# First small attention of an eight-layer kernel: pair clips, four score banks, two transpose banks

## The chip, the cores and the metric

One core of one Trainium2 chip runs the whole program as one launch. The metric is device time in microseconds, the median of several runs; smaller is better.

## The reference, cut to what matters

Eight layers follow one another, each added to its input: a small attention, a mixture of experts, a wide attention, the mixture again, a second small attention, a gated layer, a linear attention, the gated layer again. The input has 8 sequences of 512 rows of 128. The change lies in the first layer alone:

```python
CLAMP = 10000.0                       # 16 heads of 8 columns
scores = jnp.einsum('bhqd,bhkd->bhqk', qh, kh) * scale
scores = jnp.clip(jnp.nan_to_num(scores, nan=-1000000000.0), -CLAMP, CLAMP)
decay = jnp.exp(-LAMBDA_DECAY * TIME_STEP * jnp.abs(idx[:, None] - idx[None, :]))
scores = scores * decay[None, None, :, :]
scores = jnp.clip(jnp.nan_to_num(scores, nan=-1000000000.0), -CLAMP, CLAMP)
attn = jax.nn.softmax(scores, axis=-1)
out = jnp.einsum('bhqk,bhkd->bhqd', attn, vh)
```

A decay is at most 1, so the kernel clips once, ahead of the decay.

## The kernel before, in words

`attend_small` (line 357) serves both small attentions; `decay=True` is the first. Its 128 heads (8 sequences of 16) are worked in 32 groups of four, `HG = 4`; `n` counts the groups, `j` the heads of a group. A head has four query blocks `qb` of 128 rows against 512 keys, and, once it is transposed, four key blocks `kb`.

For one head, with the lines:

- TensorE, `scores` (454 to 459): four products of 96 rows (the parts of a split fp32 product) into two PSUM banks in turn, 0 and 1. Score `qb` waits until the clip two blocks before has read the bank.
- VectorE, `clip` (560 to 563): a 128x512 clip out of PSUM into `clipped`, one for each block.
- VectorE, `head` (565 to 594): the product with a strip of decays and its row maximum in one instruction (584), `clipped` to `logits`; the clip of the next block stands ahead of the product of this one, and across heads of a group that of the next head's block 0 ahead of the last product. Then `neg_top` (594), the negated maxima, releases ScalarE.
- ScalarE, `exps` (529 to 535): four exponentials, `logits` to `e`.
- TensorE, `transposes` (461 to 472): for each `kb` four 128x128 transposes of `e` into one of four banks, 2 to 5. They wait for all four exponentials of their head and for the copy of the head before out of the same bank.
- ScalarE, `copies` (519 to 527): four copies of such banks into `eT`.
- TensorE, `product` (474 to 484): the values times `eT` into bank 6. ScalarE's `copy_out` (537), TensorE's `turn` (486, bank 7) and VectorE's `finish` (603) end a group.

The order on each engine is written out by hand, in steps of one head. In step `j` TensorE (495 to 513) has the scores of head `j` and the transposes of the head two before it in turns: scores 0 and 1, transposes 0 and 1, scores 2, transposes 2, scores 3, transposes 3; then, in steps 2 and 3, half of the value products of the group before each, and in step 1 the turn. ScalarE (543 to 551) has the copies of head `j-2`, then the exponentials of head `j`. VectorE has the clips and products of head `j`. `clipped` holds the four blocks of one head, `logits` two heads, `e` one group, `eT` two groups. SyncE (413 to 446) loads the next group's queries and keys once the scores of the group before last are issued, and stores the results.

Of the kernel before, what the change touches and what calls it, by code (L numbers as in the profile page):

```python
# [20 lines left out]
ALU = mybir.AluOpType  # L21
# [6 lines left out]
P = 128  # L28
B, S, DM = 8, 512, 128
TB = S // P  # L30
# [44 lines left out]
def settle(eng, sem):  # L75

    eng.sem_inc(sem, 1)
# [279 lines left out]
def attend_small(nc, g, name, decay):  # L357
# [11 lines left out]
    with Phase(nc, name) as ph:  # L369
# [25 lines left out]
        stored = [ph.sem(f"stored{r}") for r in range(2)]  # L395
        S_BANK, TR_BANK, PV_BANK, OT_BANK = 0, 2, 6, 7
        on_dve = () if decay else (3,)
        strip_loaded = [] if decay else [ph.sem(f"strip_loaded{j}") for j in range(HG)]

        with nc.Block() as block:  # L400
# [52 lines left out]
            def _(pe):  # L453
                def scores(n, r, j, blocks):
                    for qb in blocks:

                        wait(pe, s_read, 16 * (n - 1) + 4 * j + qb - 1)
                        pe.matmul(g.ps[:, S_BANK + qb % 2, :], q4[r][0:KROWS, j, qb * P:(qb + 1) * P],  # L458
                                  k4[r][0:KROWS, j, :], start=True, stop=True).then_inc(s_ready, 1)

                def transposes(n, j, blocks):

                    pe.wait_ge(exp_done, 16 * (n - 1) + 4 * j + 4)
                    for kb in blocks:

                        wait(pe, tr_read[kb], 4 * (n - 1) + j)
                        for qb in range(TB):
                            bank = g.ps[:, TR_BANK + kb, qb * P:(qb + 1) * P]
                            block = e[:, j, qb, kb * P:(kb + 1) * P]

                            ins = pe.transpose(bank, block, g.ident[:] if decay else g.flip[:])  # L471
                        ins.then_inc(tr_ready, 1)
# [22 lines left out]
                def step(st):  # L495
# [3 lines left out]
                    for j in range(HG):  # L499

                        k, jt = (0, j - 2) if j >= 2 else (1, j + 2)
                        for blocks, turned in (((0, 1), (0, 1)), ((2,), (2,)), ((3,), (3,))):
                            if now:
                                scores(st.n(0), st.slot(0, 2), j, blocks)
                            if st.has(k):
                                transposes(st.n(k), jt, turned)
# [11 lines left out]
            def _(act):  # L518
                def copies(n, r, j):
                    for kb in range(TB):  # L520
# [3 lines left out]
                        if kb == 0 and j == 0:  # L524

                            wait(act, pv_done, n - 2)
                        act.activation(eT[r][:, j, kb, :], g.ps[:, TR_BANK + kb, :], ACT.Copy).then_inc(tr_read[kb], 1)  # L527

# [27 lines left out]
            def _(dve):  # L556
                if decay:
                    dve.wait_ge(decay_loaded, 16)

                def clip(n, j, qb):  # L560
                    dve.wait_ge(s_ready, 16 * (n - 1) + 4 * j + qb + 1)
                    dve.tensor_scalar(clipped[:, qb, :], g.ps[:, S_BANK + qb % 2, :], -CLAMP, CLAMP,  # L562
                                      ALU.max, ALU.min).then_inc(clip_done, 1)

                def head(n, r, j):
# [4 lines left out]
                    for qb in range(TB):  # L570
                        k = 16 * (n - 1) + 4 * j + qb + 1
                        cols = slice(STRIP0 - qb * P, STRIP0 - qb * P + S)
                        if decay:

                            dve.wait_ge(clip_done, k)
                            if qb + 1 < TB:
                                clip(n, j, qb + 1)
                            elif j + 1 < HG:

                                dve.wait_ge(logits_done, k - 3)  # L580
                                clip(n, j + 1, 0)
                            else:
                                settle(dve, dve_settled)
                            dve.tensor_tensor_reduce(logits[:, j % 2, qb, :], clipped[:, qb, :], decay_strip[:, cols],  # L584
# [11 lines left out]
                def copies(n, r, j):  # L596
                    for kb in on_dve:
                        dve.wait_ge(tr_ready, 16 * (n - 1) + 4 * j + kb + 1)
                        if j == 0:
                            wait(dve, pv_done, n - 2)  # L600
                        dve.tensor_copy(eT[r][:, j, kb, :], g.ps[:, TR_BANK + kb, :]).then_inc(tr_read[kb], 1)

# [1554 lines left out]
```

## Time and profile before

| | us |
|---|---|
| median of 3 runs | 4711.83 |
| lowest, highest | 4689.07, 4715.18 |
| profiled execution, its own time | 4683.12 |
| its span in the trace | 4681.6 |
| VectorE, TensorE, ScalarE busy in it | 3580.2, 3904.4, 2683.5 |

In the rows, PE is TensorE's products and PEld its weight loads, DVE VectorE, ACT ScalarE; `at_a_` names the tiles of both small attentions. An instruction's duration is from its start to its end; where the next starts before that end, the step from start to start is shorter than the duration. In a row of the timeline that stands for several instructions (x8), the duration goes from the start of the first to the end of the last.

### The profile page before, as it was taken

The page shows a single profiled execution, that of the slowest core. Times are in us where ns is not written, and L with a number is a line of the kernel's source. Part 1 is how long each engine was busy: PE and PEld are TensorE (multiplying, and loading weights), DVE is VectorE, ACT ScalarE, POOL GpSimd, SP SyncE. Part 2 cuts the span into 40 slices and gives each one's busy share as a digit, 9 for nine tenths or more (in the row PEclk, how much of TensorE's full clock was granted, in tenths as well). Part 3 has the DMA queues.
Part 4 walks back from the last instruction along what each step waited for, and adds up shares of the span by engine and source line. Part 5 has one row for each costly group of instructions (what it writes and reads, how often), then busy time and mean ns, then how long its engine had stood idle before and what let it go on. Part 6 is the DMA issues. An engine that isn't in the chain of part 4 may idle for free. (4 is left out here: it accounts for less than half of the span.)

```text
span 4681.6 us, 63326 instructions
## 1 busy us (share of the span) xinstructions
PE 3904.4 (83%) x20360; PEld 2496.8 (53%) x20360; DVE 3580.2 (76%) x7876; ACT 2683.5 (57%) x4798; POOL 879.1 (19%) x416
## 2 busy tenths in 40 slices
PE   4888887699995999999999839999569999657645
PEld 2555554588883455555555428888446666432214
DVE  3999997688885777777777478888558888579986
ACT  2888887455552556665556525555259999321202
POOL 0000000000001455655556500000000000025430
PEclk8999999899996999999999969999789999887767
DMA  6222221200004566666666220000153332100000
GB/s 177 33 37 34 36 34 27 84 33 33 26 23 73 83 91 92 87 91 87 92 90 87 40 92 32 17 33 32 43 153 60 60 60 39 26 17 7 5 26 24
DMA packets 247066, 259.02 MB, mean 55 GB/s; under 512 B 91567, under 2 KB 164719, under 8 KB 244564
## 3 DMA queue, kind: packets, MB, share of 16 engines
q1 hardware_dynamic: 246740, 254.97, 29.9%
q8 instruction: 168, 2.75, 0.3%
q14 instruction: 158, 1.29, 0.1%
HBM read 108.86 MB, written 44.34 MB: 33 GB/s over the span
## 5 line engine op out<-in xcount | busy, mean ns | idle before, releaser
L1027 DVE TENSOR_REDUCE at_b_top<-ps 128x1 f32<-128x512 f32 x1024 | 659.9, 678 | 326.2 <-PE ps L812 324.6
L941 ACT ACTIVATE at_b_e<-ps 128x512 f32<-128x512 f32 x1024 | 578.6, 598 | 464.0 <-PE ps L818 451.1
L534 ACT ACTIVATE at_a_e<-at_a_logits,at_a_neg_top 128x512 f32<-128x512 f32 x1024 | 656.1, 715 | 154.9 <-DVE at_a_neg_top L594 153.5
L716 POOL TENSOR_TENSOR at_b_e_pair<-at_b_e 128x1024 f32<-128x1024 f32 x256 | 601.2, 2379 | 550.2 <-PE ps L840 483.0
L458 PE MATMUL ps<-at_a_k,at_a_q 96*128 96x512 f32 x1024 | 476.2, 490 | 184.2 <-DVE at_a_clipped L562 118.4
L1812 ACT ACTIVATE moe_gate<-ps 128x512 f32<-128x512 f32 x512 | 306.0, 598 | 446.2 <-PE ps L1723 441.3
L812 PE MATMUL ps<-at_b_k,at_b_q 96*128 96x512 f32 x1024 | 494.7, 486 | 30.2 <-DMA at_b_k<-at_b_k_hi 26.8
L1918 DVE TENSOR_TENSOR moe_h<-moe_gate,ps 128x512 f32<-128x512 f32 x512 | 351.4, 686 | 200.2 <-ACT moe_gate L1812 181.8
L527 ACT ACTIVATE at_a_eT<-ps 128x512 f32<-128x512 f32 x896 | 461.0, 588 | 0.7 <-PE ps L471 0.4
L818 PE MATMUL ps<-at_b_q,at_b_k 98*128 98x512 f32 x1024 | 428.1, 419 | 19.2 <-ACT at_b_e L941 18.7
L1721 PE MATMUL ps<-moe_x_hi,moe_w_hi 128*128 128x512 f32 x1024 | 407.7, 398 | 19.6 <-DVE moe_h L1918 19.5
L590 DVE CUSTOM_DVE_ANT_0 at_a_logits<-ps,at_a_strip 128x512 f32<-128x512 f32 x512 | 340.5, 688 | 107.2 <-issue 32.5
L1723 PE MATMUL ps<-moe_x_lo,moe_w_hi 128*128 128x512 f32 x1024 | 400.3, 391 | 0.0
L1722 PE MATMUL ps<-moe_x_hi,moe_w_lo 128*128 128x512 f32 x1024 | 400.1, 391 | 0.0
L458 PEld LDWEIGHTS ps<-at_a_k,at_a_q 96*128 96x128 f32 x1024 | 184.6, 190 | 396.5 <-DVE at_a_clipped L562 208.6
L562 DVE TENSOR_SCALAR at_a_clipped<-ps 128x512 f32<-128x512 f32 x512 | 351.3, 686 | 38.8 <-PE ps L458 37.7
L1924 DVE TENSOR_TENSOR moe_h_lo<-moe_h,moe_h_hi 128x512 fp32r<-128x512 f32 x512 | 350.0, 684 | 0.0
L584 DVE CUSTOM_DVE_ANT_0 at_a_logits<-at_a_clipped,at_a_decay_strip 128x512 f32<-128x512 f32 x512 | 345.9, 680 | 0.0
L812 PEld LDWEIGHTS ps<-at_b_k,at_b_q 96*128 96x128 f32 x1024 | 197.0, 192 | 250.4 <-issue 112.5
L1818 ACT ACTIVATE moe_h_hi<-moe_h 128x512 fp32r<-128x512 f32 x512 | 319.6, 624 | 5.9 <-DVE moe_h L1918 5.9
L471 PE MATMUL ps<-ident,at_a_e 128*128 128x128 f32 x2048 | 287.9, 273 | 2.3 <-ACT at_a_eT L527 2.3
L471 PE MATMUL ps<-flip,at_a_e 128*128 128x128 f32 x2048 | 287.5, 273 | 0.2
(293 smaller groups left out, 6743.0 us busy)
## 6 DMA issues: line engine op xcount, KB each, us to landing
at_b_q<-at_b_q_hi SPq DMA_DIRECT2D x128, 256.0 KB, 5.5
at_b_k<-at_b_k_hi SPq DMA_DIRECT2D x128, 256.0 KB, 6.4
moe_cw<-comb_dram SPq DMA_DIRECT2D x16, 1792.0 KB, 6.5
v<-in_a_va SPq DMA_DIRECT2D x64, 256.0 KB, 3.5
at_a_v<-v SPq DMA_DIRECT2D x64, 256.0 KB, 6.5
at_b_q<-at_b_q_lo SPq DMA_DIRECT2D x64, 256.0 KB, 6.9
at_b_k<-at_b_k_lo SPq DMA_DIRECT2D x64, 256.0 KB, 6.9
moe_stage<-in_moe_w SPq DMA_DIRECT2D x16, 768.0 KB, 4.6
```

Of the source, the lines that this page charges most:

```text
L458: pe.matmul(g.ps[:, S_BANK + qb % 2, :], q4[r][0:KROWS, j, qb * P:(qb + 1) * P], k4[r][0:KROWS, j, :], start=True, stop=True).then_inc(s_r ...
L471: ins = pe.transpose(bank, block, g.ident[:] if decay else g.flip[:])
L527: act.activation(eT[r][:, j, kb, :], g.ps[:, TR_BANK + kb, :], ACT.Copy).then_inc(tr_read[kb], 1)
L534: act.activation(e[:, j, qb, :], logits[:, j % 2, qb, :], ACT.Exp, bias=neg_top[:, j % 2, qb:qb + 1]).then_inc(exp_done, 1)
L716: pool.tensor_tensor(e_pair[:, j, :, :], e[r][:, j, 0:2, :], e[r][:, j, 2:4, :], ALU.add).then_inc(pair_done, 1)
L812: pe.matmul(g.ps[:, bank, :], q4[r][0:KROWS, j, qb * P:(qb + 1) * P], k4[r][0:KROWS, j, :], start=True, stop=True).then_inc(s_ready, 1)
L818: pe.matmul(g.ps[:, ST_BANK + kb % 2, :], k4[r][0:KROWS + 2, j, kb * P:(kb + 1) * P], q4[r][0:KROWS + 2, j, :], start=True, stop=True).the ...
L941: act.activation(e[r][:, j, b, :], g.ps[:, ST_BANK + b % 2, :], ACT.Exp).then_inc(exp_done, 1)
L1027: dve.tensor_reduce(top[:, t, j, qb:qb + 1], g.ps[:, bank, :], AX_X, ALU.max).then_inc(max_done, 1)
L1721: pe.matmul(bank, w_hi[:, w0, cols], hi, start=start, stop=False)
L1722: pe.matmul(bank, w_lo[:, w0, cols], hi, start=False, stop=False)
L1723: return pe.matmul(bank, w_hi[:, w0, cols], lo, start=False, stop=stop)
```

## The change

The first small attention gets four score banks (0 to 3) and two transpose banks (4 and 5, `kb % 2`). A clip takes two blocks, 128x1024, in one instruction. TensorE's order in a step becomes scores 0 and 1, transposes 0 and 1, scores 2 and 3, transposes 2 and 3. Scores of a pair wait for the clip of the same pair of the head before; transposes 2 and 3 wait for the copies 0 and 1 of their own head, transposes 0 and 1 for the copies 2 and 3 of the head before. On VectorE a head is now: clip of pair 1, products 0 and 1, clip of the next head's pair 0, products 2 and 3 (in the last head of a group without that clip, which comes first in the next group). A clip waits for the products that read its part of `clipped`; the `settle` in this branch is gone. The second small attention keeps its banks, order and waits.

```diff
--- before.py
+++ after.py
@@ -393,7 +393,11 @@
         pv_done, o_copied, oT_ready, recip_done, o_done = (
             ph.sem(k) for k in ("pv_done", "o_copied", "oT_ready", "recip_done", "o_done"))
         stored = [ph.sem(f"stored{r}") for r in range(2)]
-        S_BANK, TR_BANK, PV_BANK, OT_BANK = 0, 2, 6, 7
+        S_BANK, PV_BANK, OT_BANK = 0, 6, 7
+
+        def tr_bank(kb):
+
+            return 4 + kb % 2 if decay else 2 + kb
         on_dve = () if decay else (3,)
         strip_loaded = [] if decay else [ph.sem(f"strip_loaded{j}") for j in range(HG)]
 
@@ -453,9 +457,12 @@
             def _(pe):
                 def scores(n, r, j, blocks):
                     for qb in blocks:
-
-                        wait(pe, s_read, 16 * (n - 1) + 4 * j + qb - 1)
-                        pe.matmul(g.ps[:, S_BANK + qb % 2, :], q4[r][0:KROWS, j, qb * P:(qb + 1) * P],
+                        if decay:
+
+                            wait(pe, clip_done, 2 * (4 * (n - 1) + j - 1) + qb // 2 + 1)
+                        else:
+                            wait(pe, s_read, 16 * (n - 1) + 4 * j + qb - 1)
+                        pe.matmul(g.ps[:, S_BANK + (qb if decay else qb % 2), :], q4[r][0:KROWS, j, qb * P:(qb + 1) * P],
                                   k4[r][0:KROWS, j, :], start=True, stop=True).then_inc(s_ready, 1)
 
                 def transposes(n, j, blocks):
@@ -463,9 +470,14 @@
                     pe.wait_ge(exp_done, 16 * (n - 1) + 4 * j + 4)
                     for kb in blocks:
 
-                        wait(pe, tr_read[kb], 4 * (n - 1) + j)
+                        if not decay:
+                            wait(pe, tr_read[kb], 4 * (n - 1) + j)
+                        elif kb >= 2:
+                            pe.wait_ge(tr_read[kb - 2], 4 * (n - 1) + j + 1)
+                        else:
+                            wait(pe, tr_read[kb + 2], 4 * (n - 1) + j)
                         for qb in range(TB):
-                            bank = g.ps[:, TR_BANK + kb, qb * P:(qb + 1) * P]
+                            bank = g.ps[:, tr_bank(kb), qb * P:(qb + 1) * P]
                             block = e[:, j, qb, kb * P:(kb + 1) * P]
 
                             ins = pe.transpose(bank, block, g.ident[:] if decay else g.flip[:])
@@ -499,7 +511,8 @@
                     for j in range(HG):
 
                         k, jt = (0, j - 2) if j >= 2 else (1, j + 2)
-                        for blocks, turned in (((0, 1), (0, 1)), ((2,), (2,)), ((3,), (3,))):
+                        for blocks, turned in (((0, 1), (0, 1)), ((2, 3), (2, 3)), ((), ())) if decay else (
+                                ((0, 1), (0, 1)), ((2,), (2,)), ((3,), (3,))):
                             if now:
                                 scores(st.n(0), st.slot(0, 2), j, blocks)
                             if st.has(k):
@@ -524,7 +537,7 @@
                         if kb == 0 and j == 0:
 
                             wait(act, pv_done, n - 2)
-                        act.activation(eT[r][:, j, kb, :], g.ps[:, TR_BANK + kb, :], ACT.Copy).then_inc(tr_read[kb], 1)
+                        act.activation(eT[r][:, j, kb, :], g.ps[:, tr_bank(kb), :], ACT.Copy).then_inc(tr_read[kb], 1)
 
                 def exps(n, j):
                     act.wait_ge(top_done, 4 * (n - 1) + j + 1)
@@ -557,10 +570,12 @@
                 if decay:
                     dve.wait_ge(decay_loaded, 16)
 
-                def clip(n, j, qb):
-                    dve.wait_ge(s_ready, 16 * (n - 1) + 4 * j + qb + 1)
-                    dve.tensor_scalar(clipped[:, qb, :], g.ps[:, S_BANK + qb % 2, :], -CLAMP, CLAMP,
-                                      ALU.max, ALU.min).then_inc(clip_done, 1)
+                def clip(n, j, pair):
+
+                    dve.wait_ge(s_ready, 16 * (n - 1) + 4 * j + 2 * pair + 2)
+                    wait(dve, logits_done, 16 * (n - 1) + 4 * j + 2 * pair - 2)
+                    dve.tensor_scalar(clipped[:, 2 * pair:2 * pair + 2, :], g.ps[:, S_BANK + 2 * pair:S_BANK + 2 * pair + 2, :],
+                                      -CLAMP, CLAMP, ALU.max, ALU.min).then_inc(clip_done, 1)
 
                 def head(n, r, j):
 
@@ -571,16 +586,12 @@
                         k = 16 * (n - 1) + 4 * j + qb + 1
                         cols = slice(STRIP0 - qb * P, STRIP0 - qb * P + S)
                         if decay:
-
-                            dve.wait_ge(clip_done, k)
-                            if qb + 1 < TB:
-                                clip(n, j, qb + 1)
-                            elif j + 1 < HG:
-
-                                dve.wait_ge(logits_done, k - 3)
+                            if qb == 0:
+                                clip(n, j, 1)
+                            elif qb == 2 and j + 1 < HG:
                                 clip(n, j + 1, 0)
-                            else:
-                                settle(dve, dve_settled)
+
+                            dve.wait_ge(clip_done, 2 * (4 * (n - 1) + j) + qb // 2 + 1)
                             dve.tensor_tensor_reduce(logits[:, j % 2, qb, :], clipped[:, qb, :], decay_strip[:, cols],
                                                      1.0, -3e38, ALU.mult, ALU.max, top[:, j % 2, qb:qb + 1]
                                                      ).then_inc(logits_done, 1)
@@ -598,7 +609,7 @@
                         dve.wait_ge(tr_ready, 16 * (n - 1) + 4 * j + kb + 1)
                         if j == 0:
                             wait(dve, pv_done, n - 2)
-                        dve.tensor_copy(eT[r][:, j, kb, :], g.ps[:, TR_BANK + kb, :]).then_inc(tr_read[kb], 1)
+                        dve.tensor_copy(eT[r][:, j, kb, :], g.ps[:, tr_bank(kb), :]).then_inc(tr_read[kb], 1)
 
                 def finish(st):
```

## Rows read from the trace of the kernel before

**Rows 1.** Page, part 1: busy us (share of the span) xinstructions.

```profile
PE 3904.4 (83%) x20360; PEld 2496.8 (53%) x20360; DVE 3580.2 (76%) x7876; ACT 2683.5 (57%) x4798; POOL 879.1 (19%) x416
```

**Rows 2.** PE, PEld, DVE, ACT, POOL busy us (x), granted clock, DMA share, GB/s.

```profile
112.00:130.00 18.00, 12.77 (x36) 7.84 (x37) 14.88 (x37) 6.61 (x12) 0.00 (x0) 0.53 0.33 42
...
250.00:370.00 120.00, 99.27 (x661) 63.34 (x661) 116.48 (x305) 103.69 (x186) 0.00 (x0) 1.00 0.24 33
```

**Rows 3.** Groups, 130 to 795 us: xcount, busy us, mean ns, idle before.

```profile
L562 DVE TENSOR_SCALAR at_a_clipped<-ps 128x512 f32<-128x512 f32 x500 | 343.1, 686 | 13.2 <-PE ps L458 12.1
...
L527 ACT ACTIVATE at_a_eT<-ps 128x512 f32<-128x512 f32 x501 | 253.9, 583 | 0.0
...
L594 DVE TENSOR_SCALAR at_a_neg_top<-at_a_top 128x4 f32<-128x4 f32 x125 | 21.3, 170 | 4.3
```

**Rows 4.** Waits, 130 to 795 us: total us, times, longest.

```profile
DVE at_a_clipped L562 <- PE ps L458: 12.1, 31, 0.4
```

**Rows 5.** Timeline around 400 us: start us, us, engine, line, form, wait.

```profile
399.96 1.04 PE L471 MATMUL ps<-ident,at_a_e 128*128 128x128 f32 x8
...
400.84 0.50 PE L458 MATMUL ps<-at_a_k,at_a_q 96*128 96x512 f32 x1
...
401.17 0.60 PE L471 MATMUL ps<-ident,at_a_e 128*128 128x128 f32 x4
...
401.53 0.69 DVE L562 TENSOR_SCALAR at_a_clipped<-ps 128x512 f32<-128x512 f32 x1
401.63 2.56 ACT L534 ACTIVATE at_a_e<-at_a_logits,at_a_neg_top 128x512 f32<-128x512 f32 x4 [0.58 <-DVE at_a_neg_top L594]
402.14 0.68 DVE L584 CUSTOM_DVE_ANT_0 at_a_logits<-at_a_clipped,at_a_decay_strip 128x512 f32<-128x512 f32 x1
...
402.75 0.69 DVE L562 TENSOR_SCALAR at_a_clipped<-ps 128x512 f32<-128x512 f32 x1
...
403.15 1.92 PE L481 MATMUL ps<-at_a_eT,at_a_v 128*32 128x512 f32 x16
...
404.10 2.03 ACT L527 ACTIVATE at_a_eT<-ps 128x512 f32<-128x512 f32 x4
...
405.00 0.74 PE L458 MATMUL ps<-at_a_k,at_a_q 96*128 96x512 f32 x2
...
405.64 0.69 DVE L562 TENSOR_SCALAR at_a_clipped<-ps 128x512 f32<-128x512 f32 x1 [0.39 <-PE ps L458]
406.25 0.68 DVE L584 CUSTOM_DVE_ANT_0 at_a_logits<-at_a_clipped,at_a_decay_strip 128x512 f32<-128x512 f32 x1
...
406.97 0.17 DVE L594 TENSOR_SCALAR at_a_neg_top<-at_a_top 128x4 f32<-128x4 f32 x1
...
407.18 2.56 ACT L534 ACTIVATE at_a_e<-at_a_logits,at_a_neg_top 128x512 f32<-128x512 f32 x4 [1.05 <-DVE at_a_neg_top L594]
```

**Rows 6.** Timeline, the end of the stage.

```profile
798.17 2.03 ACT L527 ACTIVATE at_a_eT<-ps 128x512 f32<-128x512 f32 x4
...
798.88 2.09 PE L471 MATMUL ps<-ident,at_a_e 128*128 128x128 f32 x16 [2.32 <-ACT at_a_eT L527]
```

**Rows 7.** Timeline, the start of the stage, lower clock.

```profile
114.11 1.22 PE L458 MATMUL ps<-at_a_k,at_a_q 96*128 96x512 f32 x2 [25.70 <-DMA at_a_k<-k_hi]
115.02 1.42 DVE L562 TENSOR_SCALAR at_a_clipped<-ps 128x512 f32<-128x512 f32 x2 [25.55 <-PE ps L458]
...
124.54 1.91 PE L471 MATMUL ps<-ident,at_a_e 128*128 128x128 f32 x8
...
126.10 0.78 PE L458 MATMUL ps<-at_a_k,at_a_q 96*128 96x512 f32 x1
```

**Rows 8.** Timeline, the layer behind, lower clock and full clock.

```profile
819.93 1.92 PE L1510 MATMUL ps<-out_a_oT,out_a_w 128*128 128x512 f32 x2
...
823.05 1.02 PE L1510 MATMUL ps<-out_a_oT,out_a_w 128*128 128x512 f32 x2
```

**Rows 9.** Timeline, TensorE alone, linear attention.

```profile
4287.62 2.08 PE L1221 MATMUL ps<-lin_coef,lin_from_m 128*128 128x512 f32 x2 [4.04 <-DVE lin_coef L1382]
...
4292.90 1.12 PE L1227 MATMUL ps<-lin_coef,lin_from_m 128*128 128x512 f32 x2
```

## The prediction

> **What bounds the kernel now.** I read the page's busy table, then busy time by stretch, the instruction groups and the waits of the stage, then the timeline of a few heads. VectorE and TensorE share the bound over the whole program [rows 1], but an average over eight layers says nothing of this one. The change touches only the branch `decay=True`, the first small attention, from 112 to some 810 us; for the second (`decay=False`) the banks, the order and the waits come out as they were, so its cost is nothing, and no cover is needed. In the stretch shown VectorE is busy 116.5 of 120 us, TensorE 99, ScalarE 104, at a granted clock of 1.00 [rows 2]. VectorE is the bound. Its groups say why: a head (128x512 scores times four blocks) has four clips and four products with the strip; 125 heads fell into 665 us [rows 3], so 5.32 us a head and 21.28 us a group of four, 681 us for the 32 groups. VectorE's only sizeable wait is 12.1 us in 31 pieces, one a group: the first clip of head 3 waits for its scores [rows 4]; in the timeline it is the 0.39 us ahead of 405.64, behind the value products of 403.15 [rows 5].
>
> What the reader is to take from the timeline is where the others stand. TensorE transposes head j-2 before ScalarE has got to its copies: all 16 transposes of head 0 are issued by 403.15, and the first copy starts at 404.10, straight behind the exponentials of head 1 [rows 5]. Four transpose banks are what permits that. It is the slack that the change gives away.
>
> **The change, part by part.**
>
> *Clips.* Eight VectorE instructions a head become six. A clip and the instruction behind it follow in 0.61 us (401.53, 402.14, 402.75 [rows 5]). 512 elements a partition take 686 ns where 4 take 170 [rows 3], so another 512 cost 0.52 and a pair 0.61 + 0.52 = 1.13 us to the next instruction; at least 2 x 0.52 = 1.04, at most two single ones, 1.22. I take 1.13. Two clips at 1.13 for four at 0.61 save 0.18 us a head.
>
> *The new wait on `logits_done`.* Clip pair 0 of the next head overwrites what the second product has just read, so it starts when that has ended, 0.72 instead of 0.61 behind it (406.25, 406.97 [rows 5]): 0.11 us on three heads of four. Queued behind it are that head's last two products. The other pair's wait is met by the one ahead of `neg_top`. Leaving out `settle` costs and gives nothing on a busy engine; DMA issues are not touched, and both queues' waits only come later than now, with more time for each load.
>
> *Four score banks, two transpose banks.* TensorE's step j becomes: scores 0,1 of head j; transposes 0,1 of head j-2; scores 2,3 of j; transposes 2,3 of j-2; in steps 2 and 3 the value products (1.85 us to the next score, 403.15 to 405.00 [rows 5]); in step 1 the turn, four transposes. Transposes 2,3 now wait for ScalarE's copies 0,1 **of the same head**. ScalarE runs in the order exponentials of j-1, copies of j-2, and the exponentials wait for VectorE to end head j-1. VectorE has clip pair 0 of head j ahead of its last two products of head j-1, and that clip needs scores 0,1 of head j. The scores 0,1 of head j+1 stand on TensorE behind transposes 2,3 of j-2. So there is a ring that closes once a head, and its length is a lower bound of the period however many score banks there are. Link by link, from start to start:
> - scores 0 to the clip of both: a second score 0.24 behind the first (0.74 less 0.50), and 0.64 from a score's start to VectorE's (405.00 to 405.64) [rows 5]: 0.88
> - clip pair to product 2: 1.13; product 2 to 3: 0.61
> - product 3 through `neg_top` to the first exponential (406.25, 407.18 [rows 5]): 0.93
> - four exponentials to the first copy (401.63, 404.10 [rows 5]): 2.47
> - first copy to the transpose that waits for it (798.17, 798.88, at the stage's end, where this very wait exists [rows 6]): 0.71
> - eight transposes to the next score: 0.88 (399.96, 400.84 [rows 5]); the second four wait for copy 1, 0.48 behind copy 0 (2.03 for four [rows 5] less 0.58 for one [rows 3], by three) where four transposes take 0.44: 0.92
>
> Sum 7.65 us, against 5.32 now. From step 1 to 2 the turn adds half of 0.88: 8.09. From 2 to 3 the products add 1.85: 9.50.
>
> At the group's end head 3 has no such clip inside it, so the ring opens once. From scores of head 3 at 0: exponentials of head 2 at 3.55, copies of head 1 at 6.02, its transposes 2,3 at 6.73, products, scores 0,1 of the next head 0 at 9.50. TensorE then goes through 0.24 + 0.33 (400.84 to 401.17 [rows 5]), 0.88 of transposes and a further 0.88 to the clip of scores 2,3: 11.83. VectorE: clip 12.96, product 13.57, end of it 14.29, clip of head 1, 15.42, products, exponentials of head 0 at 16.96. From these to head 2's scores 2.47 + 0.71 + 0.92 + 0.44: 21.50. Then 9.50 more: **31.00 us a group** in place of 21.28, if TensorE stays at its present rate. ScalarE (4.5 us of work a head) and VectorE (some 5.1) both have room in it. 32 x 9.72 = 311 us.
>
> *TensorE's clock.* The ring leaves TensorE idle for 4.5 to 5.6 us three times a group: it ends scores 2,3 about 2.2 us after scores 0 and waits for the copy until 6.7. Now it does not idle that long, and the stage is at 1.00. The stage's fill, at a mean of 0.53 [rows 2], shows the lower level, 1.2 GHz: 1.22 us for two scores where one takes 0.78, 0.91 from a score's start to its clip, and 1.56 from eight transposes to the score (124.54, 126.10) [rows 7]. A four-pass product of 512 columns takes two times as long there (1.92 for two at 819.93, 1.02 at 823.05 [rows 8]). In the linear attention an idle stretch of 4.04 us was followed by a pair in 2.08 us that takes 1.12 us 5.3 us later [rows 9]. I take from this that each of the three idle stretches brings the clock down for 5.3 us of work. On the ring: transposes 0.64 (1.56 less 0.92) three times, the turn 0.34, the first score behind it 0.47 (0.91 + 0.44 less 0.88), and the products another 1.85 twice, which end at about 5.3 us, so that what follows them is at the full clock again or nearly (0.2 in all for that). Together 6.6: **37.6 us a group**. 32 x (37.6 - 21.28) = 523 us.
>
> *Sum.* The profiled execution took 4683.1 us with a span of 4681.6, so 5206 on that scale. The median of the three runs is 4711.8, 28.7 above it; nothing in the profile explains that, so I add the 523 to the median: **5235 us**. The bounds of the clip pair move it by 4 clips x 0.09 x 32, 12 us.
>
> **Rivals.**
>
> *The clock stays up* (chance 0.1). For: the stage holds 1.00 through idle pieces of about 1 us now. Against: rows 9, after an idle stretch shorter than the ring's. Then only the ring counts: 4712 + 311 = 5023.
>
> *The clock stays down through most of the stage* (0.17). Between its idle stretches TensorE works 4 to 8 us, with more than half of its instructions transposes (16 to 4 scores and 8 products a head), which may be too little to bring it back. Against: the stage came up from 0.53 with the same mixture [rows 2]. All at the lower level a group costs, beyond the 6.6, 0.47 on each score at 3 and 0 (the 0.2 is in it) and about 1.4 where TensorE sets the pace in the next head 0 (an estimate, 0.63 for eight transposes, 0.47 for a pair of scores, 0.3 between them): 39.7 us, 590 more, 5302. The Trainium skill, "TensorE: Matmul & The Clock Gate", section "Part 4: PE-mode transpose", holds that a transpose does not count as work for the clock the way a matmul does. By that rule this rival would be the forecast; the stage of now, with the same share of transposes and a clock of 1.00 [rows 2], speaks against its full form.
>
> *VectorE keeps the pace and the change gives a little* (0.03): the other side. Its place is copy 0 of head j-2: if TensorE had transposes 2,3 done by the time VectorE has ended product 1 of head j-1, nothing closes. It would gain 4 x 0.18 less 3 x 0.11 plus the 0.39 of rows 4, 0.8 us a group, 25 us: 4687. In today's timeline product 1 of head 2 ends at about 404.0 and copy 0 of head 0 at 404.7, and then two transposes, the products and two scores (1.0 + 1.85 + 0.9 us) are still ahead: short by over 4 us. It decides only if the copies came ahead of the exponentials, which the code does not do.
>
> *It doesn't do what it says*: a stall that moves to another place, such as loads. Loads have a group's time ahead, 31 us or more. Nothing for it; inside the 0.03 left over.
>
> **How the numbers follow.** Forecast as worked out 0.67; clock down 0.17; clock up 0.10; gain or nothing 0.03; something longer than all these 0.03. The forecast's own range, with 4 to 7 us of lower clock after each stretch and the clip's bounds, is 5130 to 5290. To hold 8 in 10 and both clock cases that are near, 5015 to 5320. About 0.5% (24 us) is what a measurement of this kernel can tell from no change: slower 0.96, within 0.02, faster 0.02.
>
> **What would show it.** Right: the stage ends some 520 us later, at about 1330; VectorE's groups there show a pair clip x256 of about 1.2 us and, ahead of it, a wait for the scores of some 400 us or more where 12 stood; TensorE waits for ScalarE's copies at the transposes, which the stage now does nowhere but at its end, some 4.5 us three times a group; the granted clock in the stage falls to 0.6 to 0.8; the second small attention takes what it took. The stage's period is 37 to 38 us a group. Wrong: if TensorE's transposes 2,3 don't wait for copy 0 (the ring isn't there), if the clock stays at 1.00 (5023), or if VectorE shows no idle time ahead of the clips.

## The result and the profile after

The changed kernel takes 5185.2 us (median of 4 runs, 5179.6 to 5185.7) against 4713.5 for the kernel before: a ratio of 1.101, 95% interval 1.098 to 1.104. The forecast was 5235, in a range of 5015 to 5320.

The stage alone is the cleaner measure. The scores of the first small attention run from their first start to their last; for the kernel before that is 114.1 to 791.9 us, 677.8 us, by the same view as the first of these rows. They are of the kernel after, by line and by tile: the scores up to 1800 us, the product of the second small attention, and the exponentials of the wide attention, neither of which the change should touch (count, then min/median/max in ns, first and last start in us):

```profile
L465 PE MATMUL ps<-at_a_k,at_a_q x512: 387/477/796, 114.1 to 1259.4; 96*128 96x512 f32 x171
...
L601 DVE CUSTOM_DVE_ANT_0 at_a_logits<-ps,at_a_strip x512: 679/691/693, 3951.7 to 4482.7; 128x512 f32<-128x512 f32 x171
L952 ACT ACTIVATE at_b_e<-ps x1024: 590/597/653, 1977.9 to 3169.1; 128x512 f32<-128x512 f32 x171
```

and of the kernel before:

```profile
L590 DVE CUSTOM_DVE_ANT_0 at_a_logits<-ps,at_a_strip x512: 676/691/693, 3453.4 to 3985.0; 128x512 f32<-128x512 f32 x171
L941 ACT ACTIVATE at_b_e<-ps x1024: 589/597/658, 1504.9 to 2673.6; 128x512 f32<-128x512 f32 x171
```

The stage is 1145.3 us long by this mark, 467.5 more. The second small attention took 531.0 us against 531.6, untouched. The last scores are not the stage's last work. VectorE's reciprocal ends each group; of the kernel before and after:

```profile
L608 DVE RECIPROCAL at_a_r<-ps x32: 248/249/258, 172.6 to 807.9; 128x16 f32<-128x16 f32 x32
L619 DVE RECIPROCAL at_a_r<-ps x32: 249/250/258, 204.5 to 1280.2; 128x16 f32<-128x16 f32 x32
```

From the first scores at 114.1 to the last reciprocal it is 693.8 and 1166.1 us, 472.3 more. The medians differ by 471.7. The two profiled executions differ by 496.2, 23.9 more than that; 22.5 of it lies in the wide attention, whose exponentials span 1191.2 against 1168.7 us in code that is the same. It took 1173.7 to 1205.5 us in the profiles of the ten experiments, so the profiled execution of before was a quick one there.

Busy time in a stretch of the kernel after (PE, PEld, DVE, ACT and POOL busy us, granted clock, DMA share, GB/s), beside [rows 2]:

```profile
370.00:730.00 360.00, 222.51 (x1156) 142.65 (x1154) 202.35 (x456) 188.87 (x324) 0.00 (x0) 0.77 0.15 21
```

VectorE, which was busy 97% there, is busy 56%, TensorE 62%, ScalarE 52%: no engine's own work sets the pace. The waits of the kernel after, 130 to 1290 us (total us, times, longest):

```profile
PEld ps L483 <- ACT at_a_e L547: 486.2, 97, 6.1
PE ps L483 <- ACT at_a_eT L540: 444.7, 99, 5.6
DVE at_a_clipped L577 <- PE ps L465: 444.5, 86, 7.3
ACT at_a_e L547 <- DVE at_a_neg_top L605: 396.8, 94, 6.5
ACT at_a_eT L540 <- PE ps L483: 138.4, 254, 1.8
```

Each engine waits for another: transposes for copies, clips for scores, exponentials for the maxima, copies for transposes. The 99 waits of transposes for copies are about three a group, 4.5 us each on the mean. Where [rows 4] had 12.1 us in 31 pieces, the clips wait 444.5 us, up to 7.3 at a time. One turn of the ring, from head 1's exponentials to head 2's, in the timeline of the kernel after (start us, us, engine, line, form, what it waited for):

```profile
702.76 2.56 ACT L547 ACTIVATE at_a_e<-at_a_logits,at_a_neg_top 128x512 f32<-128x512 f32 x4 [3.79 <-DVE at_a_neg_top L605]
...
705.23 1.06 ACT L540 ACTIVATE at_a_eT<-ps 128x512 f32<-128x512 f32 x2
...
705.95 1.94 PE L483 MATMUL ps<-ident,at_a_e 128*128 128x128 f32 x8 [3.73 <-ACT at_a_eT L540]
...
707.82 3.64 PE L493 MATMUL ps<-at_a_eT,at_a_v 128*32 128x512 f32 x16
...
711.39 0.95 PE L465 MATMUL ps<-at_a_k,at_a_q 96*128 96x512 f32 x2
...
712.38 1.22 DVE L577 TENSOR_SCALAR at_a_clipped<-ps 128x1024 f32<-128x1024 f32 x1 [7.27 <-PE ps L465]
...
713.52 0.68 DVE L595 CUSTOM_DVE_ANT_0 at_a_logits<-at_a_clipped,at_a_decay_strip 128x512 f32<-128x512 f32 x1
...
715.07 2.56 ACT L547 ACTIVATE at_a_e<-at_a_logits,at_a_neg_top 128x512 f32<-128x512 f32 x4 [6.54 <-DVE at_a_neg_top L605]
```

Read the starts downward: 2.47, 0.72, 1.87, 3.57, 0.99, 1.14, and 1.55 to the next exponentials, 12.3 us in all. Four links are within 0.01 us of their prices (2.47, 0.71, 1.13, 0.61 + 0.93); scores to clip took 0.99 where 0.88 was the price at full clock. The transposes and the products stand at TensorE's lower level, 1.2 GHz (the granted clock is 0.50 from 705.95 to 711.39): the products' next score came after 1.85 us in [rows 5] and comes after 3.57 here.

### The profile page after: what moved, and what is told of

The parts are those of the page before. It is cut to its first block and busy times, and to the rows that moved or that the text cites. A ratio compares the mean times of both kernels' runs of the same rounds, so it can differ in the third digit from the quotient of the medians.

```text
span 5177.8 us, 62690 instructions
## 1 busy us (share of the span) xinstructions
PE 4057.0 (78%) x20360; PEld 2593.4 (50%) x20360; DVE 3607.2 (70%) x7620; ACT 2710.8 (52%) x4798; POOL 879.8 (17%) x416
## 5 line engine op out<-in xcount | busy, mean ns | idle before, releaser
L483 PE MATMUL ps<-ident,at_a_e 128*128 128x128 f32 x2048 | 368.9, 340 | 447.5 <-ACT at_a_eT L540 444.7
L577 DVE TENSOR_SCALAR at_a_clipped<-ps 128x1024 f32<-128x1024 f32 x256 | 313.2, 1224 | 516.3 <-PE ps L465 470.9
L483 PEld LDWEIGHTS ps<-ident,at_a_e 128*128 128x128 f32 x2048 | 309.0, 178 | 526.9 <-ACT at_a_e L547 489.7
L540 ACT ACTIVATE at_a_eT<-ps 128x512 f32<-128x512 f32 x896 | 487.5, 591 | 138.7 <-PE ps L483 138.4
L465 PE MATMUL ps<-at_a_k,at_a_q 96*128 96x512 f32 x1024 | 444.2, 492 | 64.4 <-DMA at_a_k<-k_hi 52.3
L595 DVE CUSTOM_DVE_ANT_0 at_a_logits<-at_a_clipped,at_a_decay_strip 128x512 f32<-128x512 f32 x512 | 329.0, 684 | 0.0
L493 PE MATMUL ps<-at_a_eT,at_a_v 128*32 128x512 f32 x2048 | 316.5, 747 | 1.2 <-ACT at_a_eT L540 1.2
```

The source lines that it names most:

```text
L465: pe.matmul(g.ps[:, S_BANK + (qb if decay else qb % 2), :], q4[r][0:KROWS, j, qb * P:(qb + 1) * P], k4[r][0:KROWS, j, :], start=True, stop ...
L540: act.activation(eT[r][:, j, kb, :], g.ps[:, tr_bank(kb), :], ACT.Copy).then_inc(tr_read[kb], 1)
```

## The experiments

Medians, ratios to the kernel before on the same chip with their intervals, the stage from first to last start of its scores, and the granted clock from 150 to 750 us. The kernel before took 4706.6 us beside the first four experiments, 4723.1 beside the next three and 4690.4 beside the last three, so that rows of different groups are compared by their ratios and stages, not by their medians:

| kernel | us | ratio (95%) | stage, us | clock |
|---|---|---|---|---|
| before | 4713.5 | 1 | 677.8 | 1.00 |
| after | 5185.2 | 1.101 (1.098 to 1.104) | 1145.3 | 0.77 |
| two transpose banks alone | 5097.0 | 1.083 (1.081 to 1.085) | 1068.9 | 0.76 |
| after, single clips | 5176.9 | 1.101 (1.098 to 1.104) | 1146.5 | 0.78 |
| after, four transpose banks | 4779.4 | 1.017 (1.015 to 1.018) | 751.3 | 0.92 |
| after, clip behind the maxima | 4791.3 | 1.019 (1.017 to 1.021) | 763.3 | 0.92 |
| after, scores first | 5175.0 | 1.096 (1.094 to 1.097) | 1127.6 | 0.81 |
| the same, TensorE kept busy | 5014.4 | 1.062 (1.060 to 1.063) | 965.3 | 1.00 |
| after, scores a head ahead | 4710.8 | 0.997 (0.996 to 0.999) | 664.1 | 0.98 |
| scores a head ahead, products last | 4696.0 | 0.999 (0.995 to 1.003) | 666.6 | 0.94 |
| scores a head ahead, clip ahead of the maxima | 4683.6 | 0.997 (0.992 to 1.001) | 651.0 | 0.99 |
| scores a head ahead, both | 4649.0 | 0.991 (0.987 to 0.995) | 634.3 | 0.95 |

In the last four kernels the scores run a head ahead of the rest, so that their last start lies earlier in the stage than it does elsewhere. For these four the reciprocals are the fairer mark:

```profile
L639 DVE RECIPROCAL at_a_r<-ps x32: 248/250/259, 173.4 to 800.8; 128x16 f32<-128x16 f32 x32
L639 DVE RECIPROCAL at_a_r<-ps x32: 242/248/259, 170.2 to 769.5; 128x16 f32<-128x16 f32 x32
```

These are scores a head ahead and both. From the first scores to the last reciprocal the kernel before takes 693.8 us and the four 686.7, 687.2, 673.5 and 654.9. Each stage comes from one profiled execution. The second small attention, which no experiment touches, spans 530.7 to 532.0 us over all twelve kernels; differences of a microsecond or two are therefore not read.

### Which part makes the loss

**Two transpose banks alone**, on the kernel before:

```diff
+        def tr_bank(kb):
+            return TR_BANK + (kb % 2 if decay else kb)
...
-                        wait(pe, tr_read[kb], 4 * (n - 1) + j)
+                        if not decay:
+                            wait(pe, tr_read[kb], 4 * (n - 1) + j)
+                        elif kb >= 2:
+                            pe.wait_ge(tr_read[kb - 2], 4 * (n - 1) + j + 1)
+                        else:
+                            wait(pe, tr_read[kb + 2], 4 * (n - 1) + j)
...
-                            bank = g.ps[:, TR_BANK + kb, qb * P:(qb + 1) * P]
+                            bank = g.ps[:, tr_bank(kb), qb * P:(qb + 1) * P]
...
-                        act.activation(eT[r][:, j, kb, :], g.ps[:, TR_BANK + kb, :], ACT.Copy).then_inc(tr_read[kb], 1)
+                        act.activation(eT[r][:, j, kb, :], g.ps[:, tr_bank(kb), :], ACT.Copy).then_inc(tr_read[kb], 1)
```

> The kernel before with one part of the change alone: two transpose banks (2 and 3) instead of four, transposes 2 and 3 waiting for the copies 0 and 1 of their own head. Single clips, two score banks and the old order stay. Ring theory (the loss is the closed chain clip of the next head, products, exponentials, copy 0, transposes 2 and 3, next scores): most of the loss is there without any pair clip, 5050 to 5250 us, transposes waiting for copies for 300 us or more in the stage, granted clock in the stage well under 1.00. Rival (the pair clip, its extra wait or the pairwise order of the scores make the loss): within 25 us of the kernel before, 4690 to 4740.

Measured: 5097 us, the stage 391.1 us longer than before, 84% of what the whole change costs, and the transposes wait 319 us for copies from 115 to 1200 us. Its waits from 150 to 750 us:

```profile
DVE at_a_clipped L570 <- PE ps L461: 222.3, 106, 3.6
PEld ps L479 <- ACT at_a_e L542: 196.4, 55, 3.8
...
PE ps L479 <- ACT at_a_eT L535: 180.3, 55, 3.5
```

Transposes wait for copies and clips for scores, with no pair clip in the kernel. The ring is there with single clips too, since the clip of the next head's block 0 stands ahead of the last product in the kernel before. How the other 76 us divide between pair clips and the pairwise order was not split up.

**Single clips** in the changed kernel:

```diff
-                    dve.tensor_scalar(clipped[:, 2 * pair:2 * pair + 2, :], g.ps[:, S_BANK + 2 * pair:S_BANK + 2 * pair + 2, :],
-                                      -CLAMP, CLAMP, ALU.max, ALU.min).then_inc(clip_done, 1)
+                    for qb in (2 * pair, 2 * pair + 1):
+                        ins = dve.tensor_scalar(clipped[:, qb, :], g.ps[:, S_BANK + qb, :], -CLAMP, CLAMP,
+                                                ALU.max, ALU.min)
+                    ins.then_inc(clip_done, 1)
```

> The changed kernel with each pair clip cut into two single clips back to back, all waits as they are. Ring theory: the clip link gets longer by about 0.08 us, three or four times in each of 32 groups, so 5190 to 5205 us. Rival (a 128x1024 clip over two banks is what costs): at least half of the loss comes back, under 4950.

Measured: 5176.9 us, under the range expected; no difference by the ratio, 1.101 again, and a stage 1.2 us longer where I expected some 10. The link did lengthen (1.21 us from a clip to the product, against 1.14), but the rest of the ring did not keep the sum; which link gave it back was not settled; TensorE's clock, 0.78 against 0.77, may be the one. The rival is out: cutting the clip over two banks into two takes nothing off.

**Four transpose banks** in the changed kernel, which leaves two for scores:

```diff
-            return 4 + kb % 2 if decay else 2 + kb
+            return 2 + kb
...
-                            wait(pe, clip_done, 2 * (4 * (n - 1) + j - 1) + qb // 2 + 1)
+                            wait(pe, clip_done, 2 * (4 * (n - 1) + j) + qb // 2)
...
-                        pe.matmul(g.ps[:, S_BANK + (qb if decay else qb % 2), :], q4[r][0:KROWS, j, qb * P:(qb + 1) * P],
+                        pe.matmul(g.ps[:, S_BANK + qb % 2, :], q4[r][0:KROWS, j, qb * P:(qb + 1) * P],
...
-                    dve.tensor_scalar(clipped[:, 2 * pair:2 * pair + 2, :], g.ps[:, S_BANK + 2 * pair:S_BANK + 2 * pair + 2, :],
+                    dve.tensor_scalar(clipped[:, 2 * pair:2 * pair + 2, :], g.ps[:, S_BANK:S_BANK + 2, :],
```

with `tr_read[kb]` of the head before as the transposes' only wait.

> The changed kernel with four transpose banks (2 to 5) again and two score banks: pair clips and pairwise order stay, a pair of scores waits for the pair clip just before it. Ring theory: no transposes wait for copies of their own head, the ring is gone; VectorE paces again with some waits for scores, 4680 to 4750 us, clock near 1.00. Rival (pair clips or the pairwise order make the loss): stays over 5000.

Measured: 4779 us. It takes back 394 of the 467.5 us, so the ring is what most of the loss is; but it is 30 us above my range, its clock is 0.92 where I expected near 1.00, and the stage is 73.5 us longer than that of the kernel before. Its clips wait 67.5 us for scores from 150 to 750 us. One such wait in its timeline:

```profile
410.88 1.92 PE L488 MATMUL ps<-at_a_eT,at_a_v 128*32 128x512 f32 x16
...
412.73 0.74 PE L465 MATMUL ps<-at_a_k,at_a_q 96*128 96x512 f32 x2
...
413.51 1.22 DVE L572 TENSOR_SCALAR at_a_clipped<-ps 128x1024 f32<-128x1024 f32 x1 [1.49 <-PE ps L465]
```

With pair clips, two score banks leave one pair: TensorE can refill it only once the pair clip has read both banks, and what stands ahead of the refill, here the products, is then VectorE's idle time. Pair clips in the pairwise order on two score banks cost 73.5 us; on four banks, with another order, they cost nothing (scores a head ahead, below). The mistake of the change is where the two came from and what the order did with that.

### Where the ring can be opened

**Clip behind the maxima**: one move on VectorE in the changed kernel, banks and TensorE's order as they are.

```diff
-                    if decay and j == 0:
+                    if decay:
                         clip(n, j, 0)
...
-                            elif qb == 2 and j + 1 < HG:
-                                clip(n, j + 1, 0)
```

> The changed kernel with one move on VectorE: the next head's pair 0 is clipped behind the last two products and the negated maxima, not ahead of the products. Banks and all TensorE and ScalarE order stay. Ring theory: the exponentials no longer hang on the next head's scores, the ring now spans two heads and allows about 22.5 us a group against 21.3 before and 36.8 in the changed kernel: 4730 to 4800 us. Rival (two transpose banks cost by themselves, through ScalarE and TensorE taking turns within a head): stays over 5050.

Measured: 4791 us, 382 us less in the stage for one clip moved behind three instructions. The exponentials of a head no longer hang on the next head's scores. Two transpose banks, by themselves or through the ring over two heads that was expected here, are left with at most 85.5 us, the distance to the stage of before.

### What the clock costs

**Scores first**, the control:

```diff
-                        for blocks, turned in (((0, 1), (0, 1)), ((2, 3), (2, 3)), ((), ())) if decay else (
+                        for blocks, turned in (((0, 1, 2, 3), (0, 1)), ((), (2, 3)), ((), ())) if decay else (
```

> The changed kernel with all four scores of a head ahead of transposes 0 and 1 on TensorE; control for the next run. Ring theory: the ring is untouched; only the start of a group gains up to 0.8 us, as its second clip finds its scores earlier: 5155 to 5190 us. A rival by which the interleaving of scores and transposes costs much: under 5100.

**TensorE kept busy**, the same with transposes written again in the idle stretch (extra work; the same values go into the same banks):

```diff
+                    if again:
+                        for kb in blocks:
+                            wait(pe, tr_read[kb + 2], 4 * (n - 1) + j)
+                        for _ in range(again):
+                            for kb in blocks:
+                                for qb in range(TB):
+                                    pe.transpose(g.ps[:, tr_bank(kb), qb * P:(qb + 1) * P],
+                                                 e[:, j, qb, kb * P:(kb + 1) * P], g.ident[:])
...
+                                transposes(st.n(k), jt, turned, (0, 5, 4, 4)[j] if decay and turned == (0, 1) else 0)
```

> The control with TensorE kept at work in its idle stretch: in heads 1, 2 and 3 of a group transposes 0 and 1 are written 5, 4 and 4 times more than needed into the same banks before they are released (the same values). This is extra work in idle time and takes nothing off the ring. If the lower clock after each idle stretch is what lengthens the group from 31.0 to 36.8 us, the clock comes back to near 1.00 and the time falls by 130 to 210 us against the control, to 4960 to 5050. If the ring is longer than I worked out and the clock is free, the time stays or rises. If transposes do not count as work for the clock, it stays within 30 us of the control.

Measured: the control's stage is 17.7 us shorter than the changed kernel's (0.8 us a group would be 25). With TensorE kept at work the granted clock is 1.00 and the stage another 162.3 us shorter, though TensorE issues 13 x 8 = 104 transposes a group for nothing. The control and it, 150 to 750 us, columns as above:

```profile
150.00:750.00 600.00, 363.80 (x1936) 238.67 (x1936) 338.60 (x768) 323.04 (x555) 0.00 (x0) 0.81 0.15 21
```

```profile
150.00:750.00 600.00, 538.32 (x4316) 437.90 (x4317) 398.48 (x901) 370.71 (x647) 0.00 (x0) 1.00 0.18 25
```

TensorE is busy 538 us of 600 in place of 364, and everyone else does more in the same time (VectorE 399 against 339). VectorE's reciprocal ends a group once; in the kernel with TensorE kept busy two of them are

```profile
408.93 0.25 DVE L627 RECIPROCAL at_a_r<-ps 128x16 f32<-128x16 f32 x1
...
439.51 0.25 DVE L627 RECIPROCAL at_a_r<-ps 128x16 f32<-128x16 f32 x1
```

30.6 us a group. The walk of the prediction gave 31.0, and 30.2 with the 0.8 of the control off. In the changed kernel four in a row are

```profile
678.36 0.25 DVE L619 RECIPROCAL at_a_r<-ps 128x16 f32<-128x16 f32 x1
...
714.94 0.25 DVE L619 RECIPROCAL at_a_r<-ps 128x16 f32<-128x16 f32 x1
...
750.49 0.25 DVE L619 RECIPROCAL at_a_r<-ps 128x16 f32<-128x16 f32 x1
...
787.57 0.25 DVE L619 RECIPROCAL at_a_r<-ps 128x16 f32<-128x16 f32 x1
```

36.6, 35.6 and 37.1 us, 36.40 on the mean of the three (the 36.8 of the expectations was 0.4 too much).

### A version that beats both

**Scores a head ahead.** The ring can also be opened on TensorE: the scores of head j+1 stand ahead of transposes 2 and 3 of head j-2, which wait for the copies.

```diff
+                            if st.has(k):
+                                transposes(st.n(k), jt, (0, 1))
+                            if now and j + 1 < HG:
+                                scores(st.n(0), st.slot(0, 2), j + 1, range(TB))
+                            elif j + 1 == HG and st.has(-1):
+                                pe.wait_ge(loaded[st.slot(-1, 2)], 16 * 6 * st.use(-1, 2))
+                                scores(st.n(-1), st.slot(-1, 2), 0, range(TB))
...
+                                for kb in (2 * j - 4, 2 * j - 3):
+                                    product(st.n(1), st.slot(1, 2), st.slot(1, 4), kb)
+                            if st.has(k):
+                                transposes(st.n(k), jt, (2, 3))
```

> The changed kernel (pair clips, four score banks, two transpose banks) with TensorE's order altered: a step has transposes 0 and 1 of head j-2, all scores of head j+1, the value products, transposes 2 and 3 of j-2. Scores run a head ahead of the wait for the copies, so the ring is open. Ring theory: VectorE paces, 0.18 us less for clips, 0.11 more for the wait on most heads, the 12 us wait of before gone: 4670 to 4715 us, clock near 1.00. Rival (two transpose banks cost by themselves): over 4800.

Measured: 4710.8 us where the kernel before took 4723.1 on this chip, the stage 13.7 us shorter by its scores and 7.1 by its last reciprocal. All that the change wanted is in it, pair clips and four score banks on two transpose banks, and it is worth a quarter of a per cent. The walk gave 25 us for pacing by VectorE. With the durations measured since, it gives less: a pair clip at 1.14 saves 0.16 us a head, 0.64 a group; three starts that wait for an ended product cost 0.19 each, 0.57; the old wait for scores gives 0.39. That is 0.46 us a group, 15 us (an estimate from these rows). From 150 to 750 us VectorE also waits for scores seven times, 5.9 us in all. ScalarE's waits for transposes, 72.3 us in 600, did not set the pace: the next run shortens them and gains nothing.

**Products last**: the products behind transposes 2 and 3 again.

```diff
-                                for kb in (2 * j - 4, 2 * j - 3):
-                                    product(st.n(1), st.slot(1, 2), st.slot(1, 4), kb)
                             if st.has(k):
                                 transposes(st.n(k), jt, (2, 3))
+                                for kb in (2 * j - 4, 2 * j - 3):
+                                    product(st.n(1), st.slot(1, 2), st.slot(1, 4), kb)
```

> The version with scores a head ahead, and the value products behind transposes 2 and 3 again (as in the changed kernel), so that they fill TensorE's wait for the copies 2 and 3 instead of delaying transposes 2 and 3. If ScalarE's 72 us of waits for transposes reach the pace, 5 to 15 us less than that version, about 15 to 30 us under the kernel before. If VectorE alone paces: the same time within 5 us, with ScalarE's wait shorter.

Measured: no gain, the stage 2.5 us longer (0.5 by the last reciprocal). ScalarE's wait did fall, to 48.4 us in the same stretch, and VectorE's pace stayed. The second expectation held.

**Clip ahead of the maxima**, on VectorE, over the group's end too:

```diff
-                    if decay and j == 0:
+                    if decay and j == 0 and n == 1:
                         clip(n, j, 0)
...
-                            elif qb == 2 and j + 1 < HG:
-                                clip(n, j + 1, 0)
...
+                    if decay and (j + 1 < HG or n < NG):
+                        clip(n, j + 1, 0)
                     dve.wait_ge(logits_done, 16 * (n - 1) + 4 * j + 4)
```

> The version with scores a head ahead, and VectorE's order altered: the clip of the next head's pair 0 stands behind the last product and ahead of the negated maxima, also over the end of a group. The two starts that wait for a product to end (0.11 us each a head) find it ended. In the changed kernel this would only lengthen the ring; with the ring open it should give up to 0.2 us a head: 10 to 28 us less than the version it is made from, unless ScalarE (about 5.05 us a head with its wait between copies 1 and 2) sets the pace first, then 10 to 15.

> Both edits together on the version with scores a head ahead. Pace by ScalarE at 5.05 us a head or VectorE at 4.95: 0.6 to 0.9% under the kernel before, 4675 to 4695 us if the kernel before is at 4715. If the two gains do not add: not under the better of the two single edits.

Measured: the clip's move alone takes 13.1 us off the stage (13.2 by the last reciprocal), within what was expected; its ratio, 0.997 (0.992 to 1.001), does not tell it from the kernel before, the stage does. Both together: 634.3 us, 43.5 under the kernel before (38.9 by the last reciprocal), and 0.991 (0.987 to 0.995) over all, at the far end of what was expected. The gains do more than add: products last gave nothing by itself, and with the clip moved it gives 16.7 us (18.6 by the last reciprocal). In the timeline of both the two waits for an ended product are gone; the clip follows the last product at 0.61 us and the maxima follow the clip at 1.14:

```profile
404.11 0.68 DVE L613 CUSTOM_DVE_ANT_0 at_a_logits<-at_a_clipped,at_a_decay_strip 128x512 f32<-128x512 f32 x1
...
404.72 1.22 DVE L597 TENSOR_SCALAR at_a_clipped<-ps 128x1024 f32<-128x1024 f32 x1
...
405.86 0.15 DVE L625 TENSOR_SCALAR at_a_neg_top<-at_a_top 128x4 f32<-128x4 f32 x1
405.92 1.21 DVE L597 TENSOR_SCALAR at_a_clipped<-ps 128x1024 f32<-128x1024 f32 x1
```

## Why the prediction was right, and by how much it was off

**The mechanism** was right: the chain clip of the next head, products, exponentials, copy 0, transposes 2 and 3, next scores closes once a head and sets the period. Taking out either end opens it (four transpose banks: 394 us back; the clip moved: 382; the scores moved: 481, or 479 by the last reciprocal), and two transpose banks on the old kernel close it.

**The ring's length at full clock**, 31.0 us a group, was right to 0.4 us (30.6 measured, where 30.2 was the walk's value with the control's 0.8 off).

**The clock's term was too large.** I took 6.6 us a group. The kept-busy kernel gives 162.3 us over 31 groups, 5.2. The largest mis-sized part is the products: both were priced at twice their time, 1.85 more each. The first product block, above, did take 3.57 to the next score, but the next one, at 719.70, had its next score at 722.73, 3.03, and the transposes ahead of it took 1.44 where I had 1.56. The granted clock is 0.50 over the first block and 0.60 over the second: there the full clock came back sooner than the 5.3 us that I had read off one place in the linear attention. Over the 47 product blocks between 300 and 1150 us the next score comes 2.99 us after the start on the mean, so the two cost 2.3 us a group and not 3.7. Against that, the transposes behind the wait took longer, 1.87 in the first case (705.95 to 707.82) and 1.78 on the mean, where I had 1.56: 0.7 a group more. The rest, some 0.7 us a group, was not divided among the links. The rates at the lower level were nearly right; for how long it lasts, one row was too little.

**Thirty-two full periods were too many.** I multiplied by 32. The first group fills the pipeline: its first heads have no transposes behind them, and it takes 26.3 us from its first score to the next group's. The last group holds 27.4 us up to its last score. So the stage, measured by its scores, is 19.5 us shorter than 32 x 36.40 = 1164.8. Then 523, less 32 x 1.20 = 38.4 for the period, less 19.5 for the two ends, plus 3.2 as the stage of before is 677.8 and not 681, is 468, and 467.5 was measured. The period itself, 36.4, lies under the 37 to 38 us that the prediction named as its sign.

**The scale.** I added the difference to the median of the runs, for want of a reason for the 28.7 us between it and the profiled execution. The later profiles give the likely one, the wide attention, which was 5 to 37 us quicker in that execution than in any of them. Adding to the median came out right: the medians differ by what the stage does.

**The clip pair** at 1.13 us was 1.14. The new wait on `logits_done` was under-priced: a clip that waits for a product to end starts 0.80 us behind that product's start (726.59 to 727.39), 0.19 more than one that does not, where I had taken the 0.11 of the maxima. With the ring closed it is hidden at two of three places. Idle stretches of TensorE were priced at 4.5 to 5.6 us; from 676 to 760 us they are 3.4 to 5.6.

**The rivals.** The clock did not stay up (0.77), nor down throughout: all at the lower level would have been 0.50. By the rule cited from the Trainium skill, "TensorE: Matmul & The Clock Gate", section "Part 4: PE-mode transpose", that a transpose does not count as work for the clock, the kept-busy kernel should have stayed at the control's 0.81: what was added there is transposes alone. It went to 1.00, so the measurement decides against the rule for the fp32 transposes of this kernel. The profile lists them as MATMUL, and no run here shows whether they run in the mode that the page means. The gain of the third rival, 25 us, is what the kernel with scores a head ahead had in reach; it got 13.7 in the stage by its scores, 7.1 to the last reciprocal, and needed the order that the change did not have.

## What to carry to other kernels

When banks are moved from one buffer to another, draw the waits as a ring: a wait on the *same* item's earlier half, behind an engine that does another item's work first, closes a chain through every engine, and its length is then a lower bound of the period, whatever the engines' loads are. Work that waits on nothing (here the next scores) belongs ahead of an instruction that waits, where both are written on one engine: the scores stood behind transposes that waited 3.4 to 5.6 us. Prefetches on another engine belong where the releases that others wait for have gone out. This ring cost twice: TensorE's idle stretches went with a granted clock of 0.77, filling them brought it to 1.00, and the slower TensorE had lengthened the group by 5.2 us.

## What was not expected

- The changed kernel's period is itself periodic: 36.6, 35.6, 37.1 us, in that order, again and again through the stage, at a mean granted clock of 0.77. With TensorE kept busy each group takes 30.6.
- TensorE doing 104 needless transposes a group made the program 161 us faster than its control (5014 against 5175).
- The wide attention, the same code in all kernels, spans 1168.7 to 1205.5 us from one profiled execution to the next, some 0.8% of the program, while the second small attention stays within 1.3 us. Comparing stages, not totals, was what made effects of 10 us readable.
- The mark of a stage must not move with the change. Counted by its last scores, the version with scores a head ahead gains 13.7 us; counted by its last reciprocal, 7.1.
